# Decoder layer with routed experts: where TensorE reads the weight column of each expert tile

**Trace summary.** How to read it: one execution, slowest core, us unless ns; L and a number is a source line. 1 busy time by engine, 2 the same in 40 slices (tenths; PEclk the granted TensorE clock), 3 DMA queues, 4 the chain that set the end, 5 groups by cost and what they waited for, 6 DMA issues and landing times. The chain is left out here.

```text
span 1620.1 us, 39879 instructions
## 1 busy us (share of the span) xinstructions
PE 1529.3 (94%) x12472; PEld 1406.8 (87%) x12473; DVE 1140.3 (70%) x2730; ACT 932.5 (58%) x2277; POOL 825.5 (51%) x766
## 2 busy tenths in 40 slices
PE   6899999999999999799999999999899779999994
PEld 5799999999999999789999899988799758888884
DVE  6788887878888886477777777778877674333553
ACT  4577777777777777444444444444366566645442
POOL 4488888878888887322222222222156574622221
PEclk9799999999999999789999999999999899999998
DMA  4221112111111121120000000000011423322453
GB/s 151 99 63 46 46 46 57 57 46 46 46 46 46 46 59 64 33 85 8 7 6 6 6 13 6 6 7 8 8 41 47 155 90 92 117 70 78 149 160 128
DMA packets 67431, 92.73 MB, mean 57 GB/s; under 512 B 7579, under 2 KB 56095, under 8 KB 67361
## 3 DMA queue, kind: packets, MB, share of 16 engines
q1 hardware_dynamic: 57664, 72.55, 15.0%
q0 software_dynamic: 6816, 16.86, 2.9%
q10 hardware_dynamic: 2880, 2.43, 0.4%
HBM read 59.67 MB, written 33.97 MB: 58 GB/s over the span
## 5 line engine op out<-in xcount | busy, mean ns | idle before, releaser
L1897 POOL TENSOR_TENSOR p<-p,rden 128x512 f32<-128x512 f32 x128 | 130.5, 1040 | 345.7 <-DVE rden L1753 345.7
L1241 POOL TENSOR_TENSOR t<-t 128x384 f32<-128x384 f32 x128 | 150.5, 1186 | 42.4 <-DVE t L1029 41.9
L2238 DVE TENSOR_TENSOR hT_lo<-ring,hT_hi 128x512 fp32r<-128x512 f32 x78 | 53.9, 691 | 160.4 <-ACT hT_hi L2154 157.2
L2314 POOL DMA_INDIRECT ys_dram<-y_out,idx_at x78 | 77.8, 997 | 170.2 <-ACT y_out L2166 153.6
L1641 ACT COPY pT<-ring 128x512 f32<-128x512 f32 x128 | 68.9, 590 | 110.1 <-PE ring L1543 109.7
L743 PE MATMUL ring<-wa_lo,xT_hi 128*128 128x384 f32 (+2 forms) x320 | 126.4, 395 | 5.5 <-ACT qkT L910 3.1
L775 PEld LDWEIGHTS ring<-v,aT 128*128 128x128 f32 x1024 | 125.0, 194 | 2.8 <-issue 1.6
L775 PE MATMUL ring<-v,aT 128*128 128x65 f32 x1024 | 123.9, 275 | 1.7 <-ACT aT L889 1.1
L1247 POOL TENSOR_TENSOR f_sb<-var_y,pow_half 128x8 f32<-128x8 f32 x64 | 114.9, 1796 | 9.9 <-DVE var_y L1059 9.8
L1631 ACT ACTIVATE p<-p 128x512 f32<-128x512 f32 x128 | 81.1, 634 | 63.2 <-DVE p L1742 62.3
L745 PE MATMUL ring<-wa_hi,xT_hi 128*128 128x384 f32 (+2 forms) x320 | 115.1, 360 | 0.0
(11 more groups left out here) (261 smaller groups left out, 5350.5 us busy)
## 6 DMA issues: line engine op xcount, KB each, us to landing
gate_all<-gate_dram SPq DMA_DIRECT2D x32, 512.0 KB, 4.4
in<-xs_dram SPq DMA_DIRECT2D x78, 129.0 KB, 2.1
xs_dram<-zero_row SPq DMA_DIRECT2D x26, 258.0 KB, 4.4
pair<-ys_dram SPq DMA_DIRECT2D x20, 256.0 KB, 3.0
in<-in_ctx SPq DMA_DIRECT2D x16, 256.0 KB, 2.7
w_raw<-in_w SPq DMA_DIRECT2D x8, 512.0 KB, 5.9
xs_dram<-zero_row SPq DMA_DIRECT2D x26, 129.0 KB, 4.6
raw<-in_w SPq DMA_DIRECT2D x1, 3072.0 KB, 10.9
```

The costliest lines, as they stand in the source:

```text
L1241: nc.gpsimd.tensor_tensor(t1[j][:], t1[j][:], t2[j][:], ALU.add).then_inc(rope_added, 1)
L1897: nc.gpsimd.tensor_tensor(p_sb[i][:], p_sb[i][:], rden[:, i, :].rearrange("p (h o) -> p h o", o=1).to_broadcast([P, 4, P]), ALU.mult).then ...
```

**Old kernel.**

- median of 3 runs: 1612.69 us (1609.11 to 1613.1)
- the profiled execution: 1621.88 us, its span 1620.1 us
- mean granted TensorE clock: 0.972 of full speed
- TensorE matmuls busy: 1529.3 us (94%)
- VectorE, ScalarE, GpSimd busy: 1140.3, 932.5, 825.5 us
- experts, first to last product: about 1298 to 1600 us

**Computes.**

```python
x = x + attention(layernorm(x)); x = x + cross_attention(layernorm(x), ctx)
# experts, on layernorm(x): D_MODEL, D_FF, N_EXPERTS, TOP_K = 256, 512, 8, 2
router_logits = einsum('bsd,de->bse', x, gate_w)
top_logits, top_idx = top_k(router_logits, TOP_K)
top_w = softmax(top_logits)
h = silu(einsum('bsd,edf->ebsf', x, w1))
y = einsum('ebsf,efd->ebsd', h, w2)
out = sum over the token's two experts of top_w * y
```

**Patch.** TensorE's program takes four registers, `column[0]` to `column[3]`, that live through the loop. In turn j, between `xT` and `y`, the column of tile j+1 is loaded into `column[(j + 1) % 4]`; `h` of tile j and, two turns later, its `y` take it from there.

```diff
         @block.tensor
         def _(pe):
+            column = [pe.alloc_register(f"column{n}") for n in range(4)]
+
             def expert_of(j):
 
-                return pe.value_load(tile_w[0:1, bass.ds(j, 1)], min_val=0, max_val=(E - 1) * EW)
+                return pe.snap(column[j % 4], min_val=0, max_val=(E - 1) * EW)
...
                 if it.has("h"):
-                    at_h = expert_of(it.at(1, 0))
+                    at_h = expert_of(j)
                 if it.has("y"):
-                    at_y = expert_of(it.at(1, -2))
+                    at_y = expert_of(j - 2)
...
                 if j == LOOP_AT - 1:
 
                     pe.wait_ge(sort.tiles_done, sort.done)
+                if 0 <= j + 1 < NT:
+
+                    pe.reg_load(column[(j + 1) % 4], tile_w[0:1, bass.ds(it.at(1, 1), 1)])
                 if it.has("y"):
```

**Effect.** Change in run time: -0.88%.

The changed kernel takes 1599.4 us, median of 5 runs (1595.8 to 1601.11), against 1612.72 us for the kernel before, median of 5 runs (1609.11 to 1614.36). The ratio is 0.9912, 95% interval 0.9898 to 0.9927, so 12 to 16 us are gained.

A forecast was written before the change was run, and what follows sets the result against it. TensorE was taken as the experts' loop's limit, losing time before tiles to its late sequencer; 12 us in the loop plus 2 outside, less 1 for the new load, gave 13 us, so 1600 us, range 1593 to 1607.

The forecast's parts named there:

- TensorE loses its time in front of a tile because its sequencer arrives late: Experts' loop, before a tile's first product: weight loads idle 10.0 us for "issue" in 180 us, the sequencer coming late.
- The two loads take some 0.9 us in a row: Before each tile: two register loads of 302 ns with register operations of about 151 ns, some 0.9 us in a row.
- Elsewhere the sequencer has lead enough; only jump and loads together are bare: Loop, once in four tiles: jump plus loads leave 0.8 us bare, the next tile loses 0.1; otherwise lead hides the loads.
- 0.8 us per turn of the loop, 12 us in all: Experts' loop: without the loads the lead nearly covers the jump, giving back 0.8 us per turn, times 15 turns: 12 us.
- 2 us outside the loop: Outside the loop: of about 13 us "issue" idle, 2 or 3 belong to last turns; 2 us of the rest gained.
- The new load costs 1 us: Mid tile, before the second product: the new load of 0.3 to 0.45 us should be hidden; 1 us taken off.
- Sum 13 us, 1600 us: Whole kernel: 13 us saved in sum, so 1600 us; faster by over 0.3% given 0.84.
- The other side: each new load stands bare in front of the second product, about 1635 us: Before the second product: no lead, 78 tiles at 0.45 us cost 35 us against 13 saved; slower given 0.05.

**Why the prediction came out right, and where its reason was wrong.**

**Main cause.** TensorE's sequencer, which reads registers, computes addresses and issues, set the pace of the loop in the kernel before, and not the matmuls. It needed 3.73 us for a tile (223.6 us for 60), the matmuls 3.48. Two checked loads of the weight column (register loads with a check of the value's range) took 1.49 us of that. The change leaves one unchecked load, with its address and the register operation for the use 0.57 us, so some 0.92 us of sequencer work per tile are gone, 2.8 us remain, and the matmuls set the pace: 3.49 us per tile (209.3 us for 60). Of the 0.92 us only 0.24 are gained; the rest is now the sequencer's slack.

The table's first column is the sequencer's work, an estimate from the traces (3.73 us, less 0.29 for a check dropped, less 0.75 for a load dropped, 0.1 more for a copy; or 2.8 us and 0.65 for each checked load added to the change). Its 3.73 us is the loop's own time, so the second column is a separate reading: 14 turns of the loop in each trace less the sequencer's gaps over 0.16 us, which takes a little too much off where there are many gaps. The whole kernel's times are from different chips. Beside the kernel before and the change, the kernel before took 1612.7 us; beside the next three kernels of the table 1616.1 us; beside the last two 1613.7 us.

| per tile | sequencer, estimated, us | sequencer without its gaps, us | loop / 60, us | whole kernel, us |
|---|---|---|---|---|
| before: two checked loads in front | 3.7 | 3.71 | 3.73 | 1612.7 |
| the change: one unchecked, mid tile | 2.8 | 2.62 | 3.49 | 1599.4 |
| two checked loads and a copy, mid tile | 3.8 | 3.76 | 3.77 | 1622.6 |
| two unchecked loads in front | 3.2 | 3.16 | 3.51 | 1603.5 |
| one checked load in front | 3.1 | 2.92 | 3.49 | 1599.0 |
| the change and one checked load | 3.45 | 3.38 | 3.55 | 1603.1 |
| the change and two checked loads | 4.1 | 4.14 | 4.14 | 1642.4 |

In all seven the loop takes, within 0.1 us per tile, the larger of the sequencer's work and the matmuls' 3.48 us, wherever the loads stand.

How much of the 13.3 us lies in the loop is less sure than the cause. The two traces differ by 14.3 us there, but in the one of the kernel before 20 of the loop's 120 loads took over 400 ns, which by estimate makes its loop some 5 us longer than with loads at the median.

Point by point (a step is the time from the first product `h` of a tile to that of the next, a turn of the loop is four tiles, and "issue" idle is time in which TensorE waited for nothing that the profile shows):

- *TensorE loses its time in front of a tile because its sequencer arrives late.* Right: "issue" idle in front of the first product fell from 22.9 to 2.7 us, and the loop's stretch has no idle matmul time left. Beside it the prediction says that ScalarE and GpSimd wait for TensorE; of GpSimd's waits the trace shows this only at second hand, 112.3 us for ScalarE's output in 180 us of the loop.
- *The two loads take some 0.9 us in a row.* Too small: it added up recorded durations of load and register operation. From start to start a checked load takes 0.65 us where its records show 0.47, and with the addresses the pair takes 1.49 us. The Trainium skill, "Perfetto Trace Analysis", section "Per-instruction lifecycle: what the profiler-reported window actually captures", says that only the execution of a sequencer's instruction is in its record, and not the waiting and the passing on of semaphores around it; the trace agrees with unrecorded time around these too, 0.18 us per checked load, though no run tells what it consists of.
- *Elsewhere the sequencer has lead enough; only jump and loads together are bare.* This is the step that failed. The four steps of a turn averaged 4.15, 3.66, 3.61 and 3.50 us before, each over 3.48, and the sequencer had next to no gap in the whole turn. Its lead in front of `h`, from its first record for it to the first weight load, was at most 0.14 us in all 60 tiles of the loop. In mid tile it was 1.1 us, so a lead was there as predicted, but less than the pair's 1.49 us. The step over the jump is the longest because the sequencer has more to do there: 0.27 us for the branch, start to start, and in 10 of 14 turns a second load of about 0.5 us. With both checked loads moved to mid tile the kernel took 1622.6 us against 1616.1 us for the kernel before on the same chip: no gain from the place. With one checked load left right behind the jump it took 1599.0 us: the whole gain without moving anything.
- *0.8 us per turn of the loop, 12 us in all.* Measured 0.95 us per turn, 14.3 us. The size is nearly right since the steps were read off the timeline, which holds for either reason, and partly by luck: 0.8 us was the loss of one turn's step over the jump, which averaged 0.67 us, and the other three steps, put at nothing in the sum, lost 0.33 us together.
- *2 us outside the loop.* Measured 2.8 us, nearly all in tiles 0 to 15.
- *The new load costs 1 us.* It cost nothing that shows in the loop: every step is 3.48 or 3.49 us, with 0.7 to 0.9 us of sequencer slack per tile.
- *Sum 13 us, 1600 us.* The medians differ by 13.3 us. The traces show 17.1 us from the first product to the last matmul, of which some 5 us may be the slow loads. The same program (four more loads stood in its source and not in the trace) took 1597.7 us in two runs on another chip, against 1616.1 us for the kernel before, 1.2% below it (interval 0.9% to 1.5%). So the gain may be a few us more than the first five runs say.
- *The other side: each new load stands bare in front of the second product, about 1635 us.* It did not happen, and its condition is now known: it needs the sequencer's total over 3.48 us. The changed kernel with two more checked loads per tile in that place took 1642.4 us, with 75.0 us of idle in front of the second product; with one more it took 1603.1 us, with 14.4 us there.

**What to carry to other kernels.**

Where matmuls are short and their addresses come from registers, add up an engine's sequencer work per turn of a loop, from start to start of its records and not by their durations, and compare it with the engine's own work: if it is larger, idle time shows wherever the queue happens to run dry, and moving the instruction that stands there gains nothing. Cut the amount: load a value once for all its uses, into a register that lives on. The range check need not go for that: with one checked load per tile this kernel took 1599.0 us, and 1597.7 us with one unchecked load on the same chip. Leave some margin, since at an estimated 3.45 us against 3.48 the loop still lost 3.5 us; with 3.1 us it lost nothing that shows, and further cuts only add slack. And have a test instruction used by something, or it may be gone from the program.

**What the runs showed of the hardware.**

Loading one word from SBUF into a register takes TensorE's sequencer 0.36 us from start to start, 0.65 us with the range check; the record shows 302 ns at the median, but single ones reach 754 ns. In the kernel before, 20 of the loop's 120 loads took over 400 ns, in the changed kernel 2 of 60. In 10 of the 14 turns behind a taken jump the second load was such a one (498 to 609 ns). With both checked loads in mid tile it was 3 of 120, and the kernel was no faster. What makes them long is open.

The jump back of a loop takes far longer on TensorE's sequencer than on those of the other engines. From the changed kernel, instructions of the line of the loop (ns minimum, median, maximum):

```profile
L141 PEldq COMPARE_BRANCH  x28: 76/207/231, 133.2 to 1567.8; - x28
...
L141 ACTq COMPARE_BRANCH  x28: 40/45/54, 134.8 to 1569.6; - x28
...
L141 POOLq COMPARE_BRANCH  x26: 40/45/45, 140.3 to 1560.3; - x26
...
L141 DVEq COMPARE_BRANCH  x25: 50/56/74, 135.3 to 1542.3; - x25
```

207 ns on TensorE against 45 to 56 ns on the others; the last of a loop, which is not taken, has 76 ns on TensorE. The Trainium skill, "Advanced Engine Details and Errata", section "Control Flow Timing", gives about 108 ns for a compare-and-branch; the measurement decides here. With slack in the changed kernel's sequencer the 207 ns are hidden whole: the step over the jump is 3.48 us like the others.
